# A deformable convolution on 32 by 32 tiles: placing jobs of 18 rows by 64 columns, one half of the width per step, convolution between the jobs, sampling calls along diagonals

## What was changed

- A placing job has both rows of a pair (`ly`) at once: there are three jobs a step instead of six. Each call has 18 rows and 64 columns of the array where it had 36 and 128, and there are 48 calls a step instead of 24. All jobs of a step write the same four banks (0 to 3), and a job is copied out with two copies of 128x720 instead of two of 128x360 for each of the six.
- `convolve_samples` runs in every step, over one half of the width, one third (one row of taps) behind each placing job. Its calls have 64 rows and 64 columns (two images at once, with the block-diagonal kernel) and 224 moving columns: 36 calls a step where there were 144 a unit. It accumulates in banks 6 and 7.
- The samples of one half only are held. `keep` saves the last rows of the step for the same half of the next unit, and `carry` puts the other half's saved rows at the top; both run on VectorE in each step. `add_up` runs once a step, over a half.
- The 16 sampling calls of a window are issued along the diagonals of the 4 by 4 grid of tiles, not column by column.
- ScalarE's three passes over the offsets (`reach_of`) become six of half the size, one behind each placing job, and write into one of two buffers.
- Rows are loaded in four transfers once all of a step's jobs are done, instead of two behind each half of its jobs; offsets come in four transfers instead of one, and output and residual move in two instead of four.

```diff
-LAT = HALVES * PART
+HALF_W = W // HALVES
+LAT = (HALVES - 1) * HALF_W + PART
+BOTH = HALVES * PART
 NR = GROUP_ROWS // LY
 QUADS = 4
+NPAIR = QUADS // 2
 RU = QUADS * LY
 DU = -(-G * NR // QUADS)
 SLOTS = TAPS * LY * LX
-LINE = (RU + LY) * LAT
+LINE = (RU + LY) * PART
...
-JOBS = LY * NP
+JOBS = NP
...
-        def job_bank(j, e):
-
-            return (2 * j + e) % 8
-
         def hats_of(j, e):
 
-            ly, pair = divmod(j, NP)
             n = 2 * NW * TAPS
-            src = ps[:, job_bank(j, e), 0:2 * n].rearrange("p (n s) -> p n s", s=2)
-            return src, some(hats, e * n * LY * LX + ly * LX + 2 * pair, (LY * LX, n), (1, 2))
+            src = ps[:, LY * e:LY * (e + 1), 0:2 * n].rearrange("p l (n s) -> p l n s", s=2)
+            return src, some(hats, e * n * LY * LX + 2 * j, (LX, LY), (LY * LX, n), (1, 2))
...
-            def load_rows(t, ly):
+            by_line = w_dram.rearrange("t b j (q l n) -> t b (j q) l n", q=2, l=LY)
+
+            def load_rows(t):
                 for e in range(2):
-                    sp.dma_start(rows[e * 2 * C:e * 2 * C + JJ * QUADS, ly, :, :],
-                                 by_line[bass.ds(t, 1), 2 * e:2 * e + 2, :, ly, :].rearrange(
-                                     "o b m n -> (o m) b n")).then_inc(rows_landed[ly], 16)
+                    for ly in range(LY):
+                        first = (e * LY + ly) * C
+                        sp.dma_start(rows[first:first + JJ * 2, :, :, :].rearrange("p b q n -> p b (q n)"),
+                                     by_line[bass.ds(t, 1), 2 * e:2 * e + 2, :, ly, :].rearrange(
+                                         "o b m n -> (o m) b n")).then_inc(rows_landed, 16)
...
             def next_rows(t):
-                for ly in range(LY):
-                    sp.wait_ge(place_done, JOBS * t + NP * (ly + 1))
-                    sp.sem_inc(waits_over, 1)
-                    load_rows(t + 1, ly)
+                sp.wait_ge(place_done, JOBS * (t + 1))
+                sp.sem_inc(waits_over, 1)
+                load_rows(t + 1)
...
+            def reach(unit, a, reached, h, j):
+                kind, scale = ((ACT.Relu, -1.0), (ACT.Abs, 1.0), (ACT.Relu, 1.0))[j]
+                src = some(o_back[:, a, :], h * HALF_W, (OPITCH, 2 * IB), (1, LX), (LX, NW))
+                dst = some(reached.rearrange("p j a n -> p (j a n)"), j * 2 * IB * BOTH + h * PART,
+                           (BOTH, 2 * IB), (NW, LX), (1, NW))
+                nc.scalar.activation(dst, src, kind, scale=scale).then_inc(reach_ready, 1)
...
+                wait_reach(unit + 3, 1 - a, unit + 2)
+                work(unit, a, lambda h, j: reach(unit + 3, 1 - a, reaches[1 - a], h, j))
...
+            def keep(t, h):
+                dve.wait_ge(samp_dve, NS * (t + 1))
+                dve.wait_ge(carried, t + 1)
                 dve.sem_inc(waits_over, 1)
-                above = sampled.rearrange("p (t n) -> p t n", t=TAPS)
-                nc.vector.tensor_copy(above[:, :, 0:LY * LAT], above[:, :, RU * LAT:]).then_inc(carried, 1)
-
-            def add_up(unit, a):
-                dve.wait_ge(acc_done, unit + 1)
-                dve.wait_ge(x1_landed[a], 64 * (unit // 2 + 1))
-
-                dve.wait_ge(out_stored[a], 64 * (unit // 2 + 1))
+                nc.vector.tensor_copy(above[:, h, :, :], tops[:, :, RU * PART:]).then_inc(kept, 1)
+
+            def carry(t, h):
+                dve.wait_ge(above_read, t + 1)
+                dve.wait_ge(kept, t + 1)
                 dve.sem_inc(waits_over, 1)
+                nc.vector.tensor_copy(tops[:, :, 0:LY * PART], above[:, 1 - h, :, :]).then_inc(carried, 1)
...
             def place_hats(j):
 
-                ly, pair = divmod(j, NP)
                 for k in range(2):
-                    for e in range(2):
-                        r = slice(e * 2 * C, e * 2 * C + JJ * QUADS)
-                        lx = 2 * pair + k
-                        moving = some(rows[r, ly, :, :].rearrange("p b n -> p (b n)"), lx * NW,
-                                      (TAPS * PART, 2), (PART, TAPS), (1, NW))
-                        dst = some(ps[:, job_bank(j, e), :], k, (2 * NW * TAPS, 2), (2, TAPS), (2 * TAPS, NW))
-                        mm = pe.matmul(dst, place_sb[r, lx, ly, :], moving, start=True, stop=True)
+                    for q in range(NPAIR):
+                        for e in range(2):
+                            for ly in range(LY):
+                                first, lx = (e * LY + ly) * C, 2 * j + k
+                                r, c = slice(first, first + JJ * 2), slice(q * 2 * Q, (q + 1) * 2 * Q)
+                                moving = some(rows[r, 0, q, lx * NW:], 0,
+                                              (NPAIR * TAPS * PART, 2), (PART, TAPS), (1, NW))
+                                dst = some(ps[c, e * LY + ly, :], k, (2 * NW * TAPS, 2), (2, TAPS), (2 * TAPS, NW))
+                                mm = pe.matmul(dst, place_sb[r, lx, :], moving, start=True, stop=True)
                 mm.then_inc(place_done, 1)
 
             def sample(i):
 
                 first, n = BATCHES[i]
                 for k, w in enumerate(range(first, first + n)):
-                    for b in range(IB):
+                    for turn_of in range(IB):
                         for g in range(QUADS):
+                            b = (g + turn_of) % IB
                             q, c = slice(g * Q, (g + 1) * Q), slice(b * C, (b + 1) * C)
                             dst = some(sets[i % 2][c, g, :], k * LX, (RUN, TAPS * LY), (1, LX))
                             at = (b * NW + w) * SLOTS
                             mm = pe.matmul(dst, turned[q, w, c], hats[q, at:at + SLOTS], start=True, stop=True)
                 mm.then_inc(samp_done, 1)
 
-            def convolve_samples():
-
-                for k in range(TAPS):
-                    ky, kx = divmod(k, 3)
-                    for j in range(QUADS):
-                        for b in range(IB):
-                            r, c = slice(b * C, (b + 1) * C), slice(j * C, (j + 1) * C)
-                            mm = pe.matmul(ps[c, 4 + b, 0:LY * W], w3[r, k, b % 2 * C:(b % 2 + 1) * C],
-                                           some(sampled[r, :], k * LINE + (j * LY + ky) * LAT + kx,
-                                                (LAT, LY), (1, W)), start=(k == 0), stop=(k == TAPS - 1))
-                    if k == 5:
-                        mm.then_inc(above_read, 1)
-                mm.then_inc(acc_done, 1)
+            def convolve_samples(ky):
+
+                for kx in range(3):
+                    k = 3 * ky + kx
+                    for half in range(2):
+                        for q in range(IP):
+                            r, c = slice(q * 2 * C, (q + 1) * 2 * C), slice(half * 2 * C, (half + 1) * 2 * C)
+                            mm = pe.matmul(ps[c, 6 + q, 0:acc_n], w3[r, k, :],
+                                           some(sampled[r, :], k * LINE + (half * HALF + ky) * PART + kx,
+                                                (PART, HALF), (1, HALF_W)), start=(k == 0), stop=(k == TAPS - 1))
+                if ky == 1:
+                    mm.then_inc(above_read, 1)
+                if ky == 2:
+                    mm.then_inc(acc_done, 1)
...
             def prepare(t, first=False):
                 pe.wait_ge(window_ready, 2 * (t + 1))
@@ -1377,30 +1414,29 @@
                     wait_samples(NS * t - 1)
                 pe.sem_inc(waits_over, 1)
                 turn()
-                wait_rows(t, 0)
+                pe.wait_ge(rows_landed, 64 * (t + 1))
                 if not first:
                     wait_samples(NS * t)
+                    pe.wait_ge(carried, t)
                 pe.sem_inc(waits_over, 1)
-                for j in range(2):
+                for j in range(JOBS):
+                    if j > 0:
+                        wait_hats(JOBS * t + j)
+                        pe.sem_inc(waits_over, 1)
                     place_hats(j)
+                    if j == 0 and not first:
+                        pe.wait_ge(turned_act, 2 * t + 1)
+                        pe.sem_inc(waits_over, 1)
+                    if not first:
+                        convolve_samples(j)
+
+            def step(t):
+                wait_hats(JOBS * (t + 1))
                 pe.wait_ge(turned_act, 2 * (t + 1))
                 pe.wait_ge(turned_dve, t + 1)
                 pe.sem_inc(waits_over, 1)
-                place_hats(2)
-                wait_rows(t, 1)
-                pe.sem_inc(waits_over, 1)
-                place_hats(3)
-                for j in range(4, JOBS):
-                    wait_hats(JOBS * t + j - 3)
-                    pe.sem_inc(waits_over, 1)
-                    place_hats(j)
-
-            def half_unit(unit, h):
-                t = HALVES * unit + h
-                wait_hats(JOBS * (t + 1))
-                pe.sem_inc(waits_over, 1)
                 sample(0)
```

(101 more changed lines are left out.)

116 lines of the change are left out of this document (62 added, 54 removed).

## What the kernel has to compute

```python
x = x + L0_conv(group_norm(x))
v = group_norm(x)
offset = conv2d(v, w_off, b_off)                     # [8, 18, 112, 112]
for k in range(9):
    ki, kj = divmod(k, 3)
    py = row - 1 + ki + offset[:, k, 0]
    px = col - 1 + kj + offset[:, k, 1]
    samples.append(bilinear_sample(v, py, px))       # zero outside
x = x + einsum('kbhwc,ock->bohw', stack(samples), w) + b
```

## Baseline

| what | value |
| --- | --- |
| median of 3 runs | 1491.81 us (1491.38 to 1493.54) |
| profiled execution | 1506.18 us, span 1504.2 us |
| TensorE matmul busy | 1269.3 us (84%) |
| VectorE, ScalarE, GpSimd busy | 852.9, 599.4, 681.5 us |
| from 700 to 1400 us | TensorE busy 93 to 96%, weight load 81 to 85%, granted clock 1.00, DMA share 0.66 to 0.79 |
| sampling, matmuls | L1344, 32*32 by 108 columns, x18560 |
| placing, matmuls | L1332, 36*128 by 180 columns, x2832 |
| convolving samples, matmuls | L1354, 32*32 by 224 columns, x8352 |
| copy of one placing job, VectorE | L1144, 128x360, 533 ns, x354 |
| copy of one placing job, ScalarE | L824, 128x360, 482 ns, x354 |
| carry, VectorE | L1156, 128x2160, 1408 ns, x29 |

### One profiled run, no edit

The page is one execution under the profiler, slowest core; times in us unless marked ns, Lnnn a source line. Parts: engine busy times, 40 slices in busy tenths (PEclk is TensorE's granted clock), DMA queues, the critical chain, the costliest instruction groups (busy, mean ns, idle before and its releaser), DMA issues.

```text
span 1504.2 us, 75053 instructions
## 1 busy us (share of the span) xinstructions
PE 1269.3 (84%) x31956; PEld 879.0 (58%) x31957; DVE 852.9 (57%) x1276; ACT 599.4 (40%) x845; POOL 681.5 (45%) x510
## 2 busy tenths in 40 slices
PE   0799999903998699878999999999999999999922
PEld 0355455501333233347888888888888888888811
DVE  4566755466666244345556565656656566666552
ACT  1000000032111112035676666667676667665402
POOL 3455454303664385704636455554646455553000
PEclk9999999956999799979999999999999999999965
DMA  9910000055555622876777777877787777866100
GB/s 254 344 51 0 0 0 0 0 181 192 155 159 163 241 55 55 262 134 140 153 164 168 160 176 151 177 154 172 156 165 169 161 177 151 181 148 146 50 13 7
DMA packets 253114, 202.68 MB, mean 135 GB/s; under 512 B 185425, under 2 KB 219435, under 8 KB 252831
## 3 DMA queue, kind: packets, MB, share of 16 engines
q1 hardware_dynamic: 251886, 187.26, 52.8%
q10 hardware_dynamic: 528, 13.70, 2.2%
q0 software_dynamic: 672, 1.42, 0.3%
HBM read 102.82 MB, written 99.52 MB: 135 GB/s over the span
## 4 chain that ended last, share of the span: by engine, by line
PE 78%; DMA 6%; DVE 5%; issue 4%; SPq 2%; ACT 2%; POOL 2%; ACTq 1%; DVEq 0%; POOLq 0%
PE ps L1293 31%; PE ps L1344 17%; PE ps L1332 15%; PE ps L1354 9%; PE ps L1318 5%; DMA early<-in_x 2%; DMA l_scratch<-mixing 1%; DMA images<-in_x 1%; DMA g_scratch<-images 1%; DVE images L1144 1%; POOL images L717 1%; ACT reached L814 1%; SPq L430 1%; DVE images L1077 1%; PE ps L1436 1%
## 5 line engine op out<-in xcount | busy, mean ns | idle before, releaser
L1293 PE MATMUL ps<-mixing,kernels 128*128 128x448 f32 (+1 forms) x1344 | 516.9, 548 | 116.9 <-POOL mixing L676 114.8
L1293 PEld LDWEIGHTS ps<-mixing,kernels 128*128 128x128 f32 (+1 forms) x1344 | 226.4, 169 | 406.1 <-issue 277.7
L676 POOL TENSOR_TENSOR mixing<-images 128x560 f32 (+1 forms) x224 | 274.5, 1257 | 304.0 <-PE ps L1293 130.4
L1344 PE MATMUL ps<-images,early 32*32 32x108 f32 x18560 | 266.5, 264 | 38.4 <-DVE images L1144 20.4
L717 POOL TENSOR_TENSOR images<-reached 72x1080 f32<-72x1080 f32 x116 | 286.4, 2489 | 17.7 <-DMA w_scratch<-images 10.6
L1344 PEld LDWEIGHTS ps<-images,early 32*32 32x32 f32 x18560 | 233.1, 103 | 78.4 <-issue 69.1
L699 POOL COPY windows<-strips 128x640 f32<-128x640 f32 x116 | 81.8, 737 | 382.0 <-PE ps L1318 362.6
L1332 PE MATMUL ps<-images,place_sb 36*128 36x180 f32 x2832 | 235.5, 319 | 1.8 <-DVE images L1144 1.5
L1139 DVE COPY images<-ps 128x648 f32<-128x648 f32 x174 | 157.9, 908 | 136.7 <-PE ps L1344 131.8
L1332 PEld LDWEIGHTS ps<-images,place_sb 36*128 36x128 f32 x2832 | 219.0, 188 | 12.3 <-issue 12.3
L778 ACT ACTIVATE early<-ps,chan 128x448 f32<-128x448 f32 (+1 forms) x56 | 35.4, 632 | 470.8 <-PE ps L1293 455.9
(11 more groups left out here) (99 smaller groups left out, 504.2 us busy)
## 6 DMA issues: line engine op xcount, KB each, us to landing
w_scratch<-images SPq DMA_DIRECT2D x232, 151.9 KB
images<-w_scratch SPq DMA_DIRECT2D x232, 151.9 KB
strips<-g_scratch SPq DMA_DIRECT2D x29, 583.0 KB, 5.0
kernels<-x_scratch SPq DMA_DIRECT2D x116, 116.0 KB, 2.6
x_scratch<-images SPq DMA_DIRECT2D x28, 464.0 KB, 2.7
images<-in_x SPq DMA_DIRECT2D x8, 1568.0 KB, 15.7
early<-in_x SPq DMA_DIRECT2D x28, 448.0 KB, 3.8
out<-mixing SPq DMA_DIRECT2D x112, 112.0 KB
```

The source lines that it names most:

```text
L676: nc.gpsimd.tensor_tensor(mixed[:, a, i, :].rearrange("p (r x) -> p r x", r=LINES), lines(images, g, n, one), lines(images, g, n, other), ...
L1293: mm = pe.matmul(conv_ps[a][0:m, i, :], kernel, mixed[:, a, i, ky * W // 2:ky * W // 2 + HALFC], start=(ky == 0), stop=(ky == 2))
L1344: mm = pe.matmul(dst, turned[q, w, c], hats[q, at:at + SLOTS], start=True, stop=True)
```

## Forecast, written ahead of the run

TensorE was taken to bound the loop: a step of 4.2 + 1.2 + 2.5 + 3.9 + 0.7 = 12.5 us, 25.0 a unit against 26.0. Saving 29 us, less about 4 for a later first step, gave 1467 us, range 1410 to 1520.

## On the chip

Run time went up by 19.4%.

The changed kernel takes 1781.1 us against 1491.6 us: a ratio of 1.194, interval [1.191, 1.197]. It is slower by a fifth, where 1467 us was forecast.

What follows compares the result with a forecast made beforehand.

Steps and rivals of the forecast that it cites:

- TensorE sets the pace in the loop: In the loop TensorE bounds the time, at 26.0 us a unit before; VectorE, ScalarE and the DMA engines have slack.
- waits hardly add: In the loop, a copy of 720 columns takes some 0.9 us and hides; VectorE has about 8 us of work a step.
- TensorE's own work: A step of the changed loop: 4.2 sampling, 1.2 turning, 2.5 placing, 3.9 convolving, 0.7 shape changes, 12.5 us in all.
- moving time shared among tiles plus 7 ns an instruction: TensorE's instruction spacing: about 0.83 ns a column shared among tiles side by side, plus about 7 ns an instruction.
- five more changes of shape: Tile shape changes in a step cost about 0.2 us each, less what the spacings already hold: 0.7 us.
- hidden behind the convolution: The copy of a placing job, some 0.9 us, hides behind a third of the convolution, 1.3 us.
- The gain forecast: In the loop, 25.0 us a unit against 26.0: 29 us saved, less about 4 us for a later first step.
- the slow sampling behind the convolution: Sampling after the convolution, where sums and offsets held the copies, was to go away; no size of its own given.
- The diagonal order: The new order of sampling calls was held to be neutral, with some chance of a gain.
- The way named as the strongest to the other side: 64 by 64 tiles at least 70 ns apart, 0.3 us drained per shape change: step 14 us, kernel about 1550; slower 0.25.

## Afterwards

### Why the prediction was wrong

**The main cause: rows of weights land too late.** The step that failed is the one that held that TensorE sets the pace in the loop and that the DMA engines have slack, with "waits hardly add", and so put no term into its sum for rows. Slack of share is not slack of time. With all later row loads left out, the changed kernel took 1533.2 us, 1.9% above the kernel before, where the change itself took 1781.1 us, 19.4% above. So 17.5 of the 19.4 points come with those transfers: 3.6 us more a step between the start of turning and the first placing (5.19 us against 1.60), and 2.0 us more in placing and convolving, much of it done at half clock (3.27 + 5.63 against 2.39 + 4.54), less 0.2 us in sampling. In the trace of the change TensorE waits for rows once a unit for 6.7 to 8.7 us, 190.8 us in all.

**Why they are late.** The first of three parts is shown by runs and is most of it; the other two are read from traces, and no run takes them back alone.

- The order of rows in memory changed, so that offsets come in four transfers of a 2 by 9 by 927 pattern instead of one of 72 rows. Their packets ran with two in flight for some 8 us a unit (7.5 to 8.9). Of the packets of rows that the same queue had issued behind them, two ninths began only when the offsets had ended; TensorE could place 13.9 us after the request. With the offsets cut into transfers of nine rows the kernel took 1618.0 us (8.6% above the kernel before), with the four transfers left as they were but issued behind the rows 1558.5 us in one run (4.3%), and with both edits 1548.6 us (3.0%). So the shape of the offset transfers and their place in the queue make 16.4 of the 19.4 points.
- A step's rows are asked for once, when its third and last job is placed; before they were asked for in two halves, the first of them after half of the jobs, and their packets ended 1.2 to 3.1 us ahead of the placing in the tighter step of a unit. A late queue makes it worse: with the eight offset transfers ahead, the request left 3.7 us after the job was done. Whether rows in two halves would be in time in the changed kernel wasn't tried.
- Even with nothing ahead of them, rows of 18 partitions need 6.8 us from request to landing. TensorE wants them 1.3 + 4.1 + 1.2 us later, the last third of the convolution, sampling and turning, and some 0.6 us of waiting for a copy. The time they have is the time they need: with both edits of the offsets, rows still came late in about one step of two, by 0.8 us on average (18 waits, 13.7 us, from 800 to 1300 us).

**The clock multiplies a wait.** After 7.7 us of idle time the granted clock stood at 0.50 (1.2 GHz), and stayed there through over 11 us of placing and convolving: a placing job took 1.5 us instead of 0.87, a third of the convolution 2.5 instead of 1.37. With the offsets in transfers of nine rows, a wait of 2.56 us was followed by the half clock too, and one of 2.67 us was not. The half clock is a consequence, not a cause of its own: with rows loaded once it was 1.00 throughout.

**The forecast of TensorE's own work was close for an undisturbed step, in part by two misses that cancel.** It gave 12.5 us: 11.8 by moving time shared among tiles plus 7 ns an instruction, and 0.7 for five more changes of shape. The quiet step took 12.2 us. Sampling, turning, placing and convolving took 4.1 + 1.2 + 2.4 + 3.9, or 11.7 us with the changes of shape inside. Weight loads did pause 0.26 to 0.33 us at each change, but no time beyond the spacings shows for it. The other 0.6 us is a wait for the copy of the last placing job, which the prediction had hidden behind the convolution. The Trainium skill, "TensorEngine Tiling (Array Packing)", section "Key Properties", says that a change of tiling mode drains the engine; the pauses of the weight loads fit that, but no run here separates a drain from another reason.

**The gain forecast did not come, even without the late rows.** By the prediction's own rows TensorE's work grew, from 23.9 us a unit (two steps of sampling, turning and placing, and one convolution) to 25.0. The gain against the 26.0 us that a unit took rested wholly on the slow sampling behind the convolution going away. It did not: with rows loaded once, a step still took 13.3 us on average, against 13.0 before. Sampling took 4.79 us on average where 4.11 is its best, with pauses that the profile puts to "issue", and turning with the wait behind it 0.4 us more than its best, since copies of the last batch of samples came late behind such pauses. In the kernel before, the slow samplings are the ones in the steps in which outputs are stored and residuals fetched (4.8 to 5.8 us in those steps and 4.16 in the others), and with rows loaded once most of them are. That is a coincidence in time; what TensorE lacks in these pauses wasn't tried and stays open.

**The diagonal order is neutral, as forecast.** It was taken back in the kernel with the offsets in transfers of nine rows. With it and without it the ratio to before was 1.086, and sampling took 4.62 and 4.58 us a step.

**The way named as the strongest to the other side was not the one taken.** The prediction feared that 64 by 64 tiles run no closer than 70 ns apart and that each change of shape drains 0.3 us. The tiles ran 54 to 55 ns apart, as estimated, and the changes of shape cost nothing beyond that.

### What to carry to other kernels

When a change re-orders data in memory, look at the first dimension of every transfer that reads it, and not only at its bytes: here the same four small transfers cost 15 points less when they stood behind the rows in the queue than ahead of them. When a producer and a consumer are brought closer together, write down for every transfer when it is asked for, how long it takes from request to landing and when it is needed; a mean DMA share of 0.66 to 0.79 told nothing of that here. Where TensorE waits, count the wait and then the slow work behind it.

### What the runs showed of the hardware

- TensorE was held idle by transfers while the share of the 16 DMA engines was 0.14 (1218 to 1219 us of the change): a low share can mean that one transfer on few engines is the bottleneck.
- Rows in packets of 4320 B, with eight to nine in flight and nothing else ahead, took 5.0 to 5.3 us a step, 295 to 310 ns a packet; before, the same bytes in packets of 2160 B ran with 8 to 9.6 in flight and took 3.5 to 5.2 us, 115 to 148 ns a packet. Larger packets did not make the transfer faster here; which of size, partitions and number of engines did it wasn't separated.
- Spacing of small-tile instructions followed one sum over all shapes, about 0.83 ns a column shared among the tiles plus 7 ns: 25 ns for 18 by 64 tiles with 180 columns (0.80 us from a placing job of 32 to the convolution behind it), 54 ns for 64 by 64 with 224 (1.30 us for 24), 13 ns for 32 by 32 with 108.
- Removing the largest wait brought out the next transfer in the same queue, the residual's: with both edits of the offsets the sum waited for it for up to 3.4 us, and TensorE for the sum for up to 2.5.
